# Layer-0 queries and keys in four parts with energies by token and key half, and the last value tile's low half moved in the head loop: a two-layer gated cross-attention kernel on Trainium2

## The chip, the cores and the metric

The kernel runs on the 8 cores of one Trainium2 chip. Each core has its own engines: TensorE (PE: matmuls, with its weight loads shown as PEld), VectorE (DVE), ScalarE (ACT), GpSimd (POOL) and SyncE (SP), which issues most of the DMAs. Each engine works through its own queue in order, and engines wait for one another through semaphores. The cores share no data while they run: each takes 256 of the 2048 tokens (4 batches of 512). The metric is the device time in microseconds of the slowest core.

## The reference, cut to what matters

```python
x = x + tanh(g_xattn[0]) * L0_xattn(layernorm(x), ctx)     # the first part of the change is here
x = x + tanh(g_ffn[0])   * L0_ffn(layernorm(x))            # SwiGLU, 2048 wide
x = x + tanh(g_xattn[1]) * L1_xattn(layernorm(x), ctx)     # the second part of the change is here
x = x + tanh(g_ffn[1])   * L1_ffn(layernorm(x))            # two of eight experts, and a shared one

def L0_xattn(x, ctx):                      # ctx: 512 tokens x 256
    query, key = ctx @ Wq.T + bq, ctx @ Wk.T + bk          # 512 x 128 each
    attention = softmax(query @ key.T)                     # 512 x 512 energies
    return x @ attention

def L1_xattn(x, ctx):                      # 16 heads of 128
    q, k, v = rmsnorm(x @ Wq), rmsnorm(ctx @ Wk), ctx @ Wv # by head
    return concat(softmax(q @ k.T / sqrt(128)) @ v) @ Wo
```

## The kernel before

Everything is computed in float32 quality from pairs: a value is split into a high half (rounded to the fast matmul format, written by ScalarE or VectorE) and a low half (the remainder, written by VectorE or GpSimd), and a product is the sum of high x high, low x high and high x low. Names in h and l (QKh, QKl, CTh, CTl, WAh, WAl) and the suffixes _hi and _lo are such halves. So almost each matmul result goes through the same steps: PSUM bank, high half, low half, next matmul. PS is the PSUM with its 8 banks of 512 columns.

The order of the work is written out by hand, as one program per engine: what stands in the code of an engine is its queue, and each wait is a line of it. Nothing is scheduled by a planner, but small tables give the order in which some tasks are dealt out.

**Layer-0 attention, energies.** After 13 warm-up matmuls TensorE projects the context into queries and keys. QK_PARTS lists three parts (which of query or key, which columns of the 512 tokens, which bank): all queries in bank 2, the first half of the keys in bank 3, the second half in bank 0. Each part takes six matmuls (two chunks of the context by three products). As a part is complete, a_qk_mm counts it. ScalarE writes the high half of parts 0 and 2 (L664), VectorE that of part 1 (L887, a_k_hi); VectorE then writes the three low halves (L893, a_qk_lo). The energies (L1203) of the four tiles of 128 query tokens go to banks 4 to 7: high x high by key halves, the rest over all 512 keys. As a tile is complete (a_e_mm), VectorE takes its maximum (L898), ScalarE the exponentials (L673), VectorE normalises (L904). In the meantime TensorE makes the value tiles of the later layer (L376), the first two of them in banks 0 and 1, the next two in banks 2 and 3. VectorE follows with the first layer norm's statistics, the low halves of these value tiles (L470, which set kv_free for the bank) and of the transposed attention (L908). TensorE transposes the first layer norm's tiles (L344) in banks 2 and 3, so it waits for kv_free2 and kv_free3, and multiplies with the attention (L1258); XTh and XTl are the transposed layer norm's halves (low: L360).

**Head loop of layer 1.** For each head h TensorE transposes the normalised probabilities of h (XN, L1342; two token tiles), makes the scores of h + 1, projects some queries (L138 to L140), multiplies earlier heads' outputs by Wo (out_product: L1368, L1369, L1371; OUT_FIRST lists which (head, tile) at which head) and multiplies the probabilities by the values (heads_out). VectorE writes for head h the low half of head h - 1's output (head_lo, L1043), the low halves of the transposed probabilities (probs_lo, L1037, two parts), the maxima of head h + 1 (L1015, L1021), its normalised rows (normalise, L1028, L1032), and sums for the queries' norms (L1005). ScalarE writes the high halves (L768, L797) and the exponentials (L762).

The value tiles that didn't fit earlier (GAP_FILL) are made around the loop's start. The last one, GAP_FILL[7], is made by TensorE in head 0 into bank 1. VectorE writes its low half at the start of head 1, after head_lo(0), and that frees bank 1, in which all products out_product(h, 1) are summed: the first of them, (0, 1), waits for kv_free1.

Of the kernel before, what the change touches and what calls it, by code (L numbers as in the profile page):

```python
# [14 lines left out]
P = 128  # L15
# [69 lines left out]
for _h, _late in ((9, []), (10, []), (11, []), (12, []), (13, [(8, 1), (9, 1)]), (14, [(10, 1)]), (15, [(11, 1)])):  # L85
    OUT_FIRST[_h] = [(_h - 1, 0)] + _late
OUT_EARLY, OUT_LAST = [(13, 1)], [(12, 1), (15, 0), (14, 1), (15, 1)]
# [64 lines left out]
def build(nc, x_in, ctx_in, wa_in, wkv_in, wb_in, wc_in, wd_in, cols_in, gate_in, b2_in, out):  # L152
    ctx = ExitStack()
    with ctx:
# [254 lines left out]
        def kv_tensor(pe, task):  # L409
# [5 lines left out]
            if task in (("V", 0, 2), ("V", 0, 3)):  # L415
                pe.wait_ge(a_qk_lo, 3)
# [94 lines left out]
        QK_PARTS = [(0, slice(0, S), 2), (1, slice(0, S // 2), 3), (1, slice(S // 2, S), 0)]  # L511
# [23 lines left out]
        with nc.Block() as block:  # L535
# [117 lines left out]
            def _(act):  # L653
# [7 lines left out]
                for n in (0, 2):  # L661
# [208 lines left out]
            def _(dve):  # L870
# [17 lines left out]
                for n, (j, cols, bank) in enumerate(QK_PARTS):  # L888
                    if n == 1:
                        dve.wait_ge(a_k_hi, 1)  # L890
                    else:
                        dve.wait_ge(a_qk_hi, n // 2 + 1)
# [162 lines left out]
                for h in range(H):  # L1055
                    if h:
                        head_lo(h - 1)
                    if h == 1:
                        kv_vector(dve, GAP_FILL[7])
# [5 lines left out]
                    if h + 1 < H:  # L1065
                        normalise(h + 1)
                    if h == 0:
# [96 lines left out]
            def _(pe):  # L1164
# [17 lines left out]
                for part in range(3):  # L1182
                    project(part, WAh, CTh, 0)
                pe.wait_ge(wa_lo, 1)
                for part in range(3):
                    project(part, WAl, CTh, 0)
                pe.wait_ge(ctx_lo, 1)
                for part in range(3):
                    project(part, WAh, CTl, 0)
                pe.wait_ge(ctx_hi, 2)  # L1190
                project(0, WAh, CTh, 1)
                project(0, WAl, CTh, 1)
                project(1, WAh, CTh, 1)
                project(2, WAh, CTh, 1)
                pe.wait_ge(ctx_lo, 2)
                project(0, WAh, CTl, 1).then_inc(a_qk_mm, 1)
                for part in (1, 2):
# [3 lines left out]
                def energies(t, q, k, cols):  # L1201

                    return nc.tensor.matmul(PS[:, 4 + t, cols], q[:, 0, t * P:(t + 1) * P], k[:, 1, cols],  # L1203
                                            start=q is k and cols.start == 0, stop=k is QKl)

                pe.wait_ge(a_qk_hi, 1)
                pe.wait_ge(a_k_hi, 1)
                for t in range(SC):
                    energies(t, QKh, QKh, slice(0, S // 2))
                pe.wait_ge(a_qk_hi, 2)  # L1210
                for t in range(SC):
                    energies(t, QKh, QKh, slice(S // 2, S))
                pe.wait_ge(a_qk_lo, 1)
                for t in range(3):
                    energies(t, QKl, QKh, slice(0, S))
                pe.wait_ge(a_qk_lo, 3)
                energies(0, QKh, QKl, slice(0, S)).then_inc(a_e_mm, 1)
                energies(3, QKl, QKh, slice(0, S))
                for t in range(1, SC):
# [328 lines left out]
```

## Time and profile before

| | |
|---|---|
| Time, median of 3 runs | 321.04 us (320.92 to 321.49) |
| Profiled execution: time | 321.12 us |
| Profiled execution: span of the slowest core (1) | 319.4 us (the others 318.3 to 319.3) |
| Granted TensorE clock | 1.00 on all cores |
| TensorE busy | 313.3 us, 98% |
| VectorE, ScalarE, GpSimd busy | 72%, 68%, 47% |
| DMA | 37.92 MB, mean 119 GB/s |

The span runs from the first to the last instruction of a core. Times in the rows are microseconds from the span's start. In a row of the timeline, equal instructions in a row are merged ("x18") and the second number reaches from the first one's start to the last one's end; matmuls are pipelined, so that one lasts longer than the step from its start to the next one's.

### The profile page before, as it was taken

How to read it: one execution, taken by the hardware profiler on the slowest of the kernel's cores; microseconds unless marked ns; L12 is line 12 of the kernel's file. 1: busy time of each engine (PE TensorE's matmuls, PEld its weight loads, DVE VectorE, ACT ScalarE, POOL GpSimd, SP SyncE). 2: the span in 40 equal slices, each digit the busy share in tenths (PEclk: the TensorE clock that was granted, in tenths of full speed). 3: DMA queues.
4: the chain of work that ended last, by engine and by line, in shares of the span. 5: the costliest groups of instructions: out<-in, count | busy, mean ns of one | idle time of the engine just before them, and what ended most of it. 6: DMA issues, size and time to landing. Idle time of an engine off the chain costs nothing.

```text
span 319.4 us, 5481 instructions; the slowest of 8 cores (318.3 to 319.4 us)
## 1 busy us (share of the span) xinstructions
PE 313.3 (98%) x2009; PEld 280.8 (88%) x2009; DVE 228.8 (72%) x410; ACT 216.6 (68%) x374; POOL 150.6 (47%) x110
## 2 busy tenths in 40 slices
PE   8999999999999999999999999999999989999996
PEld 8888899989989989888889999998988789899995
DVE  3698577655653754958988788888998657977654
ACT  3586776675775774668978687787776666947540
POOL 1347783295298297380734462544314543353410
PEclk9999999999999999999999999999999999999999
DMA  4822326736526526140240311303200523565701
GB/s 141 240 114 90 112 86 186 232 99 192 189 79 193 173 94 193 70 167 32 69 138 5 128 69 66 129 5 131 68 0 24 175 77 124 173 194 166 234 27 66
DMA packets 11456, 37.92 MB, mean 119 GB/s; under 512 B 1547, under 2 KB 1803, under 8 KB 11430
## 3 DMA queue, kind: packets, MB, share of 16 engines
q1 hardware_dynamic: 11286, 37.32, 36.3%
q8 instruction: 16, 0.26, 0.4%
q10 hardware_dynamic: 144, 0.26, 0.3%
q14 instruction: 10, 0.08, 0.1%
HBM read 37.05 MB, written 0.52 MB: 118 GB/s over the span
## 4 chain that ended last, share of the span: by engine, by line
PE 93%; DVE 4%; ACT 1%; issue 1%; POOL 0%; DVEq 0%
PE PS L138 20%; PE PS L140 19%; PE PS L139 19%; PE PS L376 13%; PE PS L1342 5%; PE PS L1368 2%; PE PS L424 2%; PE PS L1369 2%; PE PS L1371 2%; PE PS L1168 2%; PE PS L1258 2%; PE PS L1203 1%; DVE XN L1032 1%; PE PS L1177 1%; PE PS L1321 1%; PE PS L344 1%
## 5 line engine op out<-in xcount | busy, mean ns | idle before, releaser
L291 POOL TENSOR_TENSOR W_lo<-RAW,W_hi 128x1024 fp32r<-128x1024 f32 x37 | 90.3, 2444 | 69.7 <-ACT W_hi L286 68.2
L286 ACT ACTIVATE W_hi<-RAW 128x1024 fp32r<-128x1024 f32 x67 | 70.6, 1056 | 14.7 <-DMA RAW<-wd 7.0
L138 PE MATMUL PS<-XTh,W_hi 128*128 128x256 f32 x200 | 56.9, 285 | 0.1
L139 PE MATMUL PS<-XTl,W_hi 128*128 128x256 f32 x200 | 56.6, 283 | 0.0
L140 PE MATMUL PS<-XTh,W_lo 128*128 128x256 f32 x200 | 56.6, 283 | 0.0
L291 DVE TENSOR_TENSOR W_lo<-RAW,W_hi 128x1024 fp32r<-128x1024 f32 x30 | 40.0, 1337 | 15.8 <-ACT W_hi L286 15.5
L138 PEld LDWEIGHTS PS<-XTh,W_hi 128*128 128x128 f32 x200 | 38.3, 192 | 1.1 <-DVE XTl L360 0.5
L139 PEld LDWEIGHTS PS<-XTl,W_hi 128*128 128x128 f32 x200 | 38.3, 192 | 0.6
L140 PEld LDWEIGHTS PS<-XTh,W_lo 128*128 128x128 f32 x200 | 38.3, 192 | 0.0
L376 PE MATMUL PS<-W_hi,CTX_OR_PROBS 128*128 128x512 f32 x124 | 33.7, 396 | 0.0
L476 POOL TENSOR_TENSOR RK<-SSK,NHALF 128x4 f32<-128x4 f32 x16 | 20.2, 1263 | 24.2 <-DVE SSK L461 24.2
L762 ACT ACTIVATE PS<-PS,NB,RQ 128x512 f32<-128x512 f32 x32 | 24.0, 749 | 10.6 <-DVE NB L1021 10.6
L376 PEld LDWEIGHTS PS<-W_hi,CTX_OR_PROBS 128*128 128x128 f32 x124 | 22.3, 189 | 4.2 <-DVE KT L465 0.3
L1037 DVE TENSOR_TENSOR CTX_OR_PROBS<-PS,CTX_OR_PROBS 128x512 fp32r<-128x512 f32 x32 | 21.9, 686 | 4.3 <-ACT CTX_OR_PROBS L797 4.2
L1032 DVE TENSOR_SCALAR XN<-PS,RSUM 128x512 f32<-128x512 f32 x32 | 24.0, 751 | 1.1
L592 POOL TENSOR_TENSOR RQ<-VQ,NHALF 128x4 f32<-128x4 f32 x8 | 8.1, 1010 | 35.5 <-DVE VQ L1005 35.5
L1015 DVE TENSOR_REDUCE NMAX<-PS 128x1 f32<-128x512 f32 x32 | 21.8, 682 | 0.5 <-PE PS L140 0.5
L479 POOL TENSOR_TENSOR WORK<-WORK,RK 128x512 f32<-128x512 f32 x16 | 19.7, 1232 | 1.3
L461 DVE TENSOR_REDUCE SSK<-SQ 128x4 f32<-128x516 f32 x16 | 11.0, 690 | 12.7 <-ACT SQ L448 12.7
L797 ACT ACTIVATE CTX_OR_PROBS<-PS 128x512 fp32r<-128x512 f32 x32 | 17.4, 598 | 2.7 <-PE PS L1342 2.2
L376 PE MATMUL PS<-W_lo,CTX_OR_PROBS 128*128 128x512 f32 x62 | 19.0, 392 | 0.0
L138 PE MATMUL PS<-CTX_OR_PROBS,V 128*128 128x256 f32 x64 | 18.6, 290 | 0.0
(188 smaller groups left out, 797.4 us busy)
## 6 DMA issues: line engine op xcount, KB each, us to landing
RAW<-wb SPq DMA_DIRECT2D x24, 512.0 KB, 3.4
RAW<-wd SPq DMA_DIRECT2D x20, 512.0 KB, 3.6
RAW<-wc SPq DMA_DIRECT2D x16, 512.0 KB, 3.6
RAW<-wkv SPq DMA_DIRECT2D x7, 512.0 KB, 5.9
RAW<-wkv SPq DMA_DIRECT2D x2, 256.0 KB, 2.8
X<-x SPq DMA_DIRECT2D x2, 256.0 KB, 6.5
RAW<-wa SPq DMA_DIRECT2D x1, 256.0 KB, 4.3
RAW<-ctx_t ACTq DMA_DIRECT2D x1, 256.0 KB, 4.5
```

The lines of the kernel that those rows point to most:

```text
L138: nc.tensor.matmul(out, a_hi, b_hi, start=first, stop=False)
L139: nc.tensor.matmul(out, a_hi, b_lo, start=False, stop=False)
L140: return nc.tensor.matmul(out, a_lo, b_hi, start=False, stop=last)
L286: nc.scalar.activation(W_hi[:, i % RING, :], RAW[:, slot, :], ACT.Copy).then_inc(w_hi, 1)
L291: ops.tensor_tensor(W_lo[:, i % RING, :], RAW[:, raw_of(i)[0], :], f32(W_hi[:, i % RING, :]), ALU.subtract).then_inc(w_lo[LO_ON_VECTOR[i]], 1)
L376: last = nc.tensor.matmul(PS[:, KV_BANK[kv_at(task)], :], stationary, w[:, c * 512:(c + 1) * 512], start=c == 0 and k == 0, stop=c == CC - ...
L476: nc.gpsimd.tensor_tensor(RK[:, t, :], SSK[:, t, :], NHALF[:, 0:4], ALU.pow).then_inc(k_rms, 1)
L479: nc.gpsimd.tensor_tensor(k, k, RK[:, t, :].unsqueeze(2).to_broadcast([P, 4, HD]), ALU.mult).then_inc(k_norm, 1)
L762: nc.scalar.activation(PS[:, S_BANK + t, :], PS[:, S_BANK + t, :], ACT.Exp, bias=NB[:, t:t + 1], scale=RQ[:, h // 2 % 2, h % 2, t:t + 1], ...
L1015: nc.vector.tensor_reduce(NMAX[:, t:t + 1], PS[:, S_BANK + t, :], AX_X, ALU.max, negate=True).then_inc(c_max, 1)
L1032: nc.vector.tensor_scalar(P32[:, t, :], PS[:, S_BANK + t, :], RSUM[:, t:t + 1], None, ALU.mult).then_inc(c_nrm, 1)
L1037: nc.vector.tensor_tensor(CP[:, 1, half], PS[:, T_BANK + j, :], f32(CP[:, 0, half]), ALU.subtract).then_inc(c_t_lo, 1)
```

## The change

Layer 0: QK_PARTS has four parts now, the first and the second half of the queries and of the keys, with the banks 2, 3, 1 and 0, so that all 24 projections have 256 columns; in the second chunk the two first halves are finished first. ScalarE writes three of the high halves (parts 0, 2, 3), VectorE one high half and four low halves. The energies are issued by pairs of query tiles and by halves of the keys, with waits for each part; tiles 2 and 3 keep whole products for the low halves. The two value tiles that waited for all low halves wait for the fourth now.

Head loop: VectorE writes the low half of GAP_FILL[7] in head 1 after the normalised rows of head 2, and out_product(0, 1) is issued in head 2 ahead of that head's products. The order of the products among themselves stays.

```diff
+OUT_FIRST[1], OUT_FIRST[2] = OUT_FIRST[1][:1], OUT_FIRST[1][1:] + OUT_FIRST[2]
...
             if task in (("V", 0, 2), ("V", 0, 3)):
-                pe.wait_ge(a_qk_lo, 3)
+                pe.wait_ge(a_qk_lo, 4)
...
-        QK_PARTS = [(0, slice(0, S), 2), (1, slice(0, S // 2), 3), (1, slice(S // 2, S), 0)]
+        FRONT, BACK = slice(0, S // 2), slice(S // 2, S)
+        QK_PARTS = [(0, FRONT, 2), (1, FRONT, 3), (0, BACK, 1), (1, BACK, 0)]
...
-                for n in (0, 2):
+                for n in (0, 2, 3):
                     j, cols, bank = QK_PARTS[n]
                     act.wait_ge(a_qk_mm, n + 1)
...
-                        dve.wait_ge(a_qk_hi, n // 2 + 1)
+                        dve.wait_ge(a_qk_hi, max(n, 1))
...
                     if h:
                         head_lo(h - 1)
-                    if h == 1:
-                        kv_vector(dve, GAP_FILL[7])
                     probs_lo(h, 0)
...
                     if h + 1 < H:
                         normalise(h + 1)
+                    if h == 1:
+                        kv_vector(dve, GAP_FILL[7])
...
-                for part in range(3):
+                for part in range(4):
                     project(part, WAh, CTh, 0)
...
                 pe.wait_ge(ctx_hi, 2)
-                project(0, WAh, CTh, 1)
-                project(0, WAl, CTh, 1)
-                project(1, WAh, CTh, 1)
-                project(2, WAh, CTh, 1)
+                for part in range(2):
+                    project(part, WAh, CTh, 1)
+                    project(part, WAl, CTh, 1)
+                for part in (2, 3):
+                    project(part, WAh, CTh, 1)
                 pe.wait_ge(ctx_lo, 2)
-                project(0, WAh, CTl, 1).then_inc(a_qk_mm, 1)
-                for part in (1, 2):
+                for part in range(2):
+                    project(part, WAh, CTl, 1).then_inc(a_qk_mm, 1)
+                for part in (2, 3):
                     project(part, WAl, CTh, 1)
                     project(part, WAh, CTl, 1).then_inc(a_qk_mm, 1)
...
-                for t in range(SC):
-                    energies(t, QKh, QKh, slice(0, S // 2))
+                energies((0, 1), QKh, QKh, FRONT)
                 pe.wait_ge(a_qk_hi, 2)
-                for t in range(SC):
-                    energies(t, QKh, QKh, slice(S // 2, S))
+                energies((2, 3), QKh, QKh, FRONT)
                 pe.wait_ge(a_qk_lo, 1)
-                for t in range(3):
-                    energies(t, QKl, QKh, slice(0, S))
+                energies((0, 1), QKl, QKh, FRONT)
+                pe.wait_ge(a_qk_hi, 3)
+                energies(range(SC), QKh, QKh, BACK)
+                energies((0, 1), QKl, QKh, BACK)
+                pe.wait_ge(a_qk_lo, 2)
+                energies((0, 1), QKh, QKl, FRONT)
                 pe.wait_ge(a_qk_lo, 3)
-                energies(0, QKh, QKl, slice(0, S)).then_inc(a_e_mm, 1)
-                energies(3, QKl, QKh, slice(0, S))
-                for t in range(1, SC):
-                    energies(t, QKh, QKl, slice(0, S)).then_inc(a_e_mm, 1)
+                energies((2, 3), QKl, QKh, whole)
+                pe.wait_ge(a_qk_lo, 4)
+                energies((0, 1), QKh, QKl, BACK)
+                energies((2, 3), QKh, QKl, whole)
```

TensorE's energies, before, with the semaphores that each waits for (a_qk_hi, a_k_hi and a_qk_lo count the parts' high and low halves; KT is the memory in which queries and keys lie):

```order
14 L1203 MATMUL PS<-KT 128x256 [waits a_k_hi,a_qk_hi]
15 L1203 MATMUL PS<-KT 128x256 x3
16 L1203 MATMUL PS<-KT 128x256 [waits a_qk_hi]
17 L1203 MATMUL PS<-KT 128x256 x3
18 L1203 MATMUL PS<-KT 128x512 [waits a_qk_lo]
19 L1203 MATMUL PS<-KT 128x512 x2
20 L1203 MATMUL PS<-KT 128x512 [waits a_qk_lo]
21 L1203 MATMUL PS<-KT 128x512 x4
```

The same place after the change, from its fourth energy on (ahead of these are the three that begin tiles 0, 1 and 2):

```order
16 L1208 MATMUL PS<-KT 128x256
17 L1208 MATMUL PS<-KT 128x256 [waits a_qk_lo]
18 L1208 MATMUL PS<-KT 128x256
19 L1208 MATMUL PS<-KT 128x256 [waits a_qk_hi]
20 L1208 MATMUL PS<-KT 128x256 x5
21 L1208 MATMUL PS<-KT 128x256 [waits a_qk_lo]
22 L1208 MATMUL PS<-KT 128x256
23 L1208 MATMUL PS<-KT 128x512 [waits a_qk_lo]
24 L1208 MATMUL PS<-KT 128x512
25 L1208 MATMUL PS<-KT 128x256 [waits a_qk_lo]
26 L1208 MATMUL PS<-KT 128x256
27 L1208 MATMUL PS<-KT 128x512 x2
```

Before, tile 0 is complete with row 20, the twelfth of 16 energies; after the change tiles 0 and 1 are complete with rows 25 and 26, the 17th and 18th of 20, and tiles 2 and 3 with row 27.

VectorE in head 1, before, from the low half of head 0's output to head 2's normalised rows (KT holds head outputs here, V is the value tile, CTX_OR_PROBS the transposed probabilities, XN the normalised rows):

```order
124 L1043 TENSOR_TENSOR KT<-PS,KT 128x256 [waits c_o_hi]
125 L470 TENSOR_TENSOR V<-PS,V 128x512 [waits v_hi]
126 L1037 TENSOR_TENSOR CTX_OR_PROBS<-PS,CTX_OR_PROBS 128x512 [waits c_t_hi]
127 L1015 TENSOR_REDUCE NMAX<-PS 128x1 [waits c_s_mm]
128 L1021 TENSOR_SCALAR NB<-NMAX,RQ 128x1 [waits c_exp,c_rq,c_max]
129 L1015 TENSOR_REDUCE NMAX<-PS 128x1 [waits c_s_mm]
130 L1021 TENSOR_SCALAR NB<-NMAX,RQ 128x1 [waits c_exp,c_max]
131 L1037 TENSOR_TENSOR CTX_OR_PROBS<-PS,CTX_OR_PROBS 128x512 [waits c_t_hi]
132 L1028 RECIPROCAL RSUM<-SUMS 128x1 [waits c_exp]
133 L1032 TENSOR_SCALAR XN<-PS,RSUM 128x512 [waits c_t_mm,c_rsum]
134 L1028 RECIPROCAL RSUM<-SUMS 128x1 [waits c_exp]
135 L1032 TENSOR_SCALAR XN<-PS,RSUM 128x512 [waits c_rsum]
```

After the change, the end of the same stretch and the first of head 2:

```order
133 L1030 RECIPROCAL RSUM<-SUMS 128x1 [waits c_exp]
134 L1034 TENSOR_SCALAR XN<-PS,RSUM 128x512 [waits c_rsum]
135 L471 TENSOR_TENSOR V<-PS,V 128x512 [waits v_hi]
136 L1007 TENSOR_REDUCE VQ<-SQ_Q 128x2 [waits c_rq,c_q_pow]
137 L1045 TENSOR_TENSOR KT<-PS,KT 128x256 [waits c_o_hi]
138 L1039 TENSOR_TENSOR CTX_OR_PROBS<-PS,CTX_OR_PROBS 128x512 [waits c_t_hi]
```

The value tile's low half (row 125 before) stands behind the second scaling (row 135 after).

TensorE in head 1, before, from the products by Wo to the first of heads_out:

```order
846 L1368 MATMUL PS<-W_hi,KT 128x512 [waits kv_free0,c_o_hi,w_lo_pool]
847 L1369 MATMUL PS<-W_lo,KT 128x512
848 L1371 MATMUL PS<-W_hi,KT 128x512 [waits c_o_lo]
849 L1368 MATMUL PS<-W_hi,KT 128x512 [waits kv_free1,c_o_hi,w_lo_pool]
850 L1369 MATMUL PS<-W_lo,KT 128x512
851 L1371 MATMUL PS<-W_hi,KT 128x512 [waits c_o_lo]
852 L138 MATMUL PS<-CTX_OR_PROBS,V 128x256 [waits c_t_lo,c_o_lo]
```

After the change, the same place:

```order
852 L1378 MATMUL PS<-W_hi,KT 128x512 [waits kv_free0,c_o_hi,w_lo_pool]
853 L1379 MATMUL PS<-W_lo,KT 128x512
854 L1381 MATMUL PS<-W_hi,KT 128x512 [waits c_o_lo]
855 L139 MATMUL PS<-CTX_OR_PROBS,V 128x256 [waits c_t_lo,c_o_lo]
856 L140 MATMUL PS<-CTX_OR_PROBS,V 128x256
```

The three matmuls that wait for kv_free1 have left head 1; they stand in head 2, between the projected queries and the products (1, 0) and (1, 1).

## Rows read from the trace of the kernel before

**Rows 1.** The page: busy time by engine, and the chain that ended last

```profile
PE 313.3 (98%) x2009; PEld 280.8 (88%) x2009; DVE 228.8 (72%) x410; ACT 216.6 (68%) x374; POOL 150.6 (47%) x110
...
PE 93%; DVE 4%; ACT 1%; issue 1%; POOL 0%; DVEq 0%
```

**Rows 2.** TensorE's waits over the span: total, times, longest

```profile
PE PS L1203 <- DVE KT L887: 0.4, 1, 0.4
PE PS L1342 <- DVE XN L1032: 0.2, 1, 0.2
```

**Rows 3.** Timeline of TensorE, layer 0: start, length, instructions, [idle before <- releaser]

```profile
6.68 3.35 PE L1177 MATMUL PS<-CTX_OR_PROBS,KT 128*128 128x512 f32 x18
10.46 3.04 PE L1203 MATMUL PS<-KT 128*128 128x256 f32 x16 [0.43 <-DVE KT L887]
```

**Rows 4.** Timelines of ScalarE and VectorE there: high halves, low halves, maxima

```profile
9.59 0.69 ACT L664 ACTIVATE KT<-PS,COLS 128x512 fp32r<-128x512 f32 x1 [3.02 <-PE PS L1177]
...
10.18 0.47 ACT L664 ACTIVATE KT<-PS,COLS 128x256 fp32r<-128x256 f32 x1
...
9.84 0.48 DVE L887 TENSOR_SCALAR KT<-PS,COLS 128x256 fp32r<-128x256 f32 x1 [2.20 <-PE PS L1177]
10.31 1.53 DVE L893 SCALAR_TENSOR_TENSOR KT<-PS,COLS,KT 128x512 fp32r<-128x512 f32 x3
...
11.37 0.48 DVE L893 SCALAR_TENSOR_TENSOR KT<-PS,COLS,KT 128x256 fp32r<-128x256 f32 x1
...
12.63 2.49 DVE L898 TENSOR_REDUCE NMAX<-PS 128x1 f32<-128x512 f32 x4 [0.78 <-PE PS L1203]
```

**Rows 5.** Timeline of TensorE: five energies of 256 columns, eight products of 512

```profile
10.66 0.76 PE L1203 MATMUL PS<-KT 128*128 128x256 f32 x5
...
13.34 1.98 PE L376 MATMUL PS<-W_hi,CTX_OR_PROBS 128*128 128x512 f32 x8
```

**Rows 6.** Busy time in a stretch, and timelines of VectorE and TensorE

```profile
12.63:24.91 12.28, 12.28 (x65) 10.27 (x64) 12.07 (x25) 10.36 (x21) 4.44 (x7) 1.00 0.44 145
...
21.33 0.68 DVE L470 TENSOR_TENSOR V<-PS,V 128x512 fp32r<-128x512 f32 x1
...
22.36 0.60 PE L344 MATMUL PS<-IDENT,XN 128*128 128x128 f32 x4
```

(The first row's columns: stretch and its length, busy us with instructions of PE, PEld, DVE, ACT and POOL, granted clock, DMA share, GB/s.)

**Rows 7.** Head 2's transposes: the scaling on VectorE, weight load and matmuls

```profile
161.68 0.75 DVE L1032 TENSOR_SCALAR XN<-PS,RSUM 128x512 f32<-128x512 f32 x1
...
162.48 0.14 PEld L1342 LDWEIGHTS PS<-IDENT,XN 128*128 128x128 f32 x1 [0.26 <-DVE XN L1032]
...
162.18 0.63 PE L1342 MATMUL PS<-IDENT,XN 128*128 128x128 f32 x2
```

**Rows 8.** Timelines: XTl of tile 0, and TensorE's products with it

```profile
24.91 0.68 DVE L360 TENSOR_TENSOR XTl<-PS,XTh 128x512 fp32r<-128x512 f32 x1
...
25.96 1.18 PE L1258 MATMUL PS<-KT,XTl 128*128 128x512 f32 x4
```

**Rows 9.** Timelines of ScalarE and VectorE in head 1

```profile
156.64 0.62 ACT L797 ACTIVATE CTX_OR_PROBS<-PS 128x512 fp32r<-128x512 f32 x1
...
157.14 0.68 DVE L470 TENSOR_TENSOR V<-PS,V 128x512 fp32r<-128x512 f32 x1
...
157.74 0.68 DVE L1037 TENSOR_TENSOR CTX_OR_PROBS<-PS,CTX_OR_PROBS 128x512 fp32r<-128x512 f32 x1
...
159.31 0.75 ACT L762 ACTIVATE PS<-PS,NB,RQ 128x512 f32<-128x512 f32 x1 [0.61 <-DVE NB L1021]
```

**Rows 10.** Timeline of TensorE: out product (0, 1) and the first of heads_out

```profile
160.06 0.40 PE L1368 MATMUL PS<-W_hi,KT 128*128 128x512 f32 x1
...
160.75 0.28 PE L138 MATMUL PS<-CTX_OR_PROBS,V 128*128 128x256 f32 x1
```

**Rows 11.** Busy time from 163 to 215, and VectorE's wait in head 2

```profile
163.00:215.00 52.00, 52.00 (x358) 47.83 (x357) 44.12 (x100) 39.91 (x84) 20.85 (x11) 1.00 0.22 72
...
163.70 0.69 DVE L1037 TENSOR_TENSOR CTX_OR_PROBS<-PS,CTX_OR_PROBS 128x512 fp32r<-128x512 f32 x1 [0.48 <-ACT CTX_OR_PROBS L797]
```

More of the change, by code:

```diff
@@ L1181, in _ @@
                 pe.wait_ge(ctx_hi, 1)
-                for part in range(3):
+                for part in range(4):
                     project(part, WAh, CTh, 0)
                 pe.wait_ge(wa_lo, 1)
-                for part in range(3):
+                for part in range(4):
                     project(part, WAl, CTh, 0)
                 pe.wait_ge(ctx_lo, 1)
-                for part in range(3):
+                for part in range(4):
                     project(part, WAh, CTl, 0)
                 pe.wait_ge(ctx_hi, 2)
-                project(0, WAh, CTh, 1)
@@ L1198, in _, with energies @@
+                for part in (2, 3):
                     project(part, WAl, CTh, 1)
                     project(part, WAh, CTl, 1).then_inc(a_qk_mm, 1)
-                def energies(t, q, k, cols):
-                    return nc.tensor.matmul(PS[:, 4 + t, cols], q[:, 0, t * P:(t + 1) * P], k[:, 1, cols],
-                                            start=q is k and cols.start == 0, stop=k is QKl)
+                def energies(tiles, q, k, cols):
+                    for t in tiles:
+                        last = nc.tensor.matmul(PS[:, 4 + t, cols], q[:, 0, t * P:(t + 1) * P], k[:, 1, cols],
+                                                start=q is k and cols.start == 0, stop=k is QKl and cols.stop == S)
+                        if k is QKl and cols.stop == S:
+                            last.then_inc(a_e_mm, 1)
@@ L1206, in _ @@
+                whole = slice(0, S)
                 pe.wait_ge(a_qk_hi, 1)
                 pe.wait_ge(a_k_hi, 1)
-                for t in range(SC):
-                    energies(t, QKh, QKh, slice(0, S // 2))
+                energies((0, 1), QKh, QKh, FRONT)
                 pe.wait_ge(a_qk_hi, 2)
-                for t in range(SC):
-                    energies(t, QKh, QKh, slice(S // 2, S))
+                energies((2, 3), QKh, QKh, FRONT)
                 pe.wait_ge(a_qk_lo, 1)
-                for t in range(3):
-                    energies(t, QKl, QKh, slice(0, S))
+                energies((0, 1), QKl, QKh, FRONT)
```

## The prediction

> **What bounds the kernel now.** I read the page first: TensorE is busy for 98% of the span and carries 93% of the chain that ended last [rows 1]. So only two things can move the time: work put on TensorE's stream, and time in which it stands still. The list of TensorE's waits over the whole span comes next. It is short, and the change touches two of its entries [rows 2]: 0.4 us before the first energies of layer 0, and the wait for VectorE's normalised rows XN (L1032) in the head loop. Third come the two places in time order, with a neighbouring row for every instruction that is split or moved.
>
> The profiled execution took 321.12 us (span 319.4), 0.08 above the median of the runs, 321.04. I sum against 321.12 and take 0.08 off at the end.
>
> **Part 1, layer 0: the way to the first energies.** TensorE issues 18 projections from 6.68, is held 0.43, and starts its 16 energies at 10.46 [rows 3]. It is held by the high half of the first keys, which VectorE writes from 9.84 to 10.32; ScalarE writes that of all queries from 9.59 to 10.28 [rows 4]. Count projections in halves of 256 columns: 24 both before and after. Before, the first keys are complete after 22 halves, afterwards after 20; the first queries after 20 and 19.
>
> A half steps by 0.12 us (five in 0.76, of which the last lasts 0.28), a whole of 512 columns by 0.227 in the steady stretch (eight in 1.98, the last 0.40) [rows 5, 10], and 0.23 among the projections and energies. A split therefore costs about 0.01 and there are ten: six projections, four energies. The first six cost 0.03 ahead of the keys, so these come 2 x 0.12 - 0.03 = 0.21 earlier. The queries' first half is also shorter on ScalarE (0.47 for 0.69 [rows 4]) and ends near 9.97, so the keys stay the last: TensorE starts energies at 10.46 - 0.21 = 10.25. Four energy splits give back 0.04: the last energy is issued by 13.17 in place of 13.34, so **TensorE is 0.17 ahead**.
>
> The new waits between the energies cost nothing: ScalarE's second query half ends near 10.34 and is wanted at 10.57, the closest of them (0.15 from an end to a start, as 10.32 to 10.46 above). VectorE's four low halves cost 4 x 0.39 + 0.09 = 1.65 (each 0.48, overlapping the next by 0.09) for 1.53 before, but start 0.2 earlier and are wanted later than they are ready. The added ScalarE instruction delays the value tile's high half by less than 0.1, wanted only at 13.17.
>
> The Trainium skill, page TensorE: Matmul & The Clock Gate, section Back-to-back issue gap, speaks against the splits: it gives a sustained stream of loads and matmuls 81 ns at 128 columns and 131 at 512. Interpolated to 98 at 256, an estimate from that page, ten splits would cost 0.65. The rows above have both sizes in this kernel and disagree; by them it is 0.1.
>
> **What part 1 costs behind it.** The first softmax tile is completed later in the list. Before, its last energy starts after 8 halves and 4 wholes, 8 x 0.12 + 3 x 0.23 = 1.65 after the first starts; afterwards after 14 halves and 2 wholes, 2.14. That is 0.49 later, less 0.11 since the last is a half, less 0.21: **VectorE's first maximum starts 0.17 later**, 12.80 for 12.63. From 12.63 to 24.91 VectorE works 12.07 of 12.28 us [rows 6], the rest being 0.035 gaps between its own instructions. It has no slack, so all it does there is 0.17 later.
>
> Who waits for that? The transposes of the first layer norm (22.36 on TensorE) need bank 2, which VectorE frees with the low half of value tile 2 at 21.33 + 0.68 = 22.01 [rows 6], afterwards at 22.18. A wait ended by VectorE takes 0.05 to the weight load (162.43 to 162.48) and about 0.06 more until the stream is in step [rows 7], so the transposes can start at 22.29. TensorE would be there at 22.36 - 0.17 = 22.19. It is held 0.10 and keeps **0.07 to 0.08 of its 0.17**. The next deadline is as close: XTl of tile 0 ends at 24.91 + 0.68 = 25.59, afterwards 25.76, plus 0.11 is 25.87, and TensorE comes at 25.96 - 0.08 = 25.88 [rows 8]. From there the chain of layer norms starts from TensorE's own transposes, so the 0.08 travels on. Bounds: -0.17 if no deadline bites; +0.14 if the maximum slips by the whole 0.38 (0.24 of it is slack, 22.36 less 22.01 + 0.11).
>
> **Part 2, head 1: the moved low half and the moved product.** Before, VectorE does the last value tile's low half at 157.14 and only then the low half of head 1's probabilities at 157.74; their high half was ready on ScalarE at 156.64 + 0.62 = 157.26 [rows 9]. Without the value tile it starts at 157.29, **0.45 earlier**. Everything to the end of head 2's second normalised tile is VectorE's own chain: two maxima, a low half, two scalings. ScalarE's exponentials sit in it, but ScalarE waits 0.61 there for VectorE [rows 9]. So the tile ends at 161.98 for 162.43 [rows 7].
>
> TensorE needs that tile for the second of head 2's transposes. Before, it arrives at 162.18 and the first two take 0.63 [rows 7]; four take 0.60 without a hold [rows 6], so two 0.38: held 0.25. The out product (0, 1) has to leave head 1, since its bank is freed by the moved low half; its three matmuls take 160.75 - 160.06 = 0.69 of TensorE's stream [rows 10]. So TensorE arrives at 161.49, and the tile comes only 0.45 earlier: held 0.25 + 0.69 - 0.45 = 0.49. The three matmuls then run in head 2. That would be free only if TensorE stood still there, but from 163 to 215 it is busy 52.00 of 52.00 us [rows 11]. **Part 2 costs 0.69 - 0.45 = +0.24.** In other words, the product covered a wait in head 1, and it moves to where there is none.
>
> The moved low half itself costs nothing: it and head 1's query sums now run from 161.90 to 162.90, then head 1's output low half to 163.24, just before the high half that VectorE awaits there (it is idle 0.48 before 163.70 [rows 11], which becomes 163.25). Bounds: if VectorE's 0.45 doesn't reach TensorE, +0.69; if the hold vanishes, -0.25.
>
> **Sum.** 321.12 - 0.08 + 0.24 = 321.28; against the median, **321.2 us**. The end behind it follows TensorE, so nothing absorbs or enlarges this.
>
> **Rivals.**
> - Both parts pay in full: no softmax deadline bites (-0.17) and the hold in head 2 vanishes (-0.25), 321.04 - 0.42 = 320.6. For it: both deadlines of part 1 hang on hundredths. Against it: in head 2 the rows give TensorE 0.69 and VectorE 0.45.
> - Slower: head 2's normalised rows come no earlier, because the exponentials or maxima start by something that I took to be done. Then TensorE waits the full 0.69 and part 1 stays at -0.08: +0.61, 321.7. It decides at the end of the second scaling: if that is near 162.4, this is it. Against it: ScalarE's 0.61 of waiting.
> - The change does nothing measurable in either place: the hold before the energies only moves behind them and the product finds a wait in head 2. 321.0. Against it: no such wait is in the trace.
> - Each added matmul is dear, by half a step of 0.06 for a weight load that isn't covered: ten cost 0.6, 321.8. Against it are the half's 0.12 steps, each with its own load. The Trainium skill's gap rule, quoted above, is this mechanism.
>
> **How the numbers follow.** Forecast (320.9 to 321.5) 0.64, full gain 0.12, no earlier rows 0.12, nothing 0.10, dear splits 0.02. A measurement of this kernel tells about 0.2% (0.64 us) from no change, so faster is below 320.4 and slower above 321.7. The full gain passes 320.4 only with luck in the runs: faster 0.05. The slow rival lies at its edge: about half of it and the splits give slower 0.08. The rest, 0.87, is no change. The range takes in the bounds: 321.04 - 0.42 = 320.6 and 321.04 + 0.69 + 0.14 = 321.9.
>
> **What would show it.** Energies starting at 10.25 and ending 0.17 earlier; the first maximum at 12.80; a hold of TensorE of about 0.1 at 22.2 to 22.3; head 2's second scaling near 161.9 (with part 1's 0.08); TensorE held some 0.49 there, and the product behind it in a stretch without waits. Wrong if the hold in head 2 is not longer than before, or if TensorE reaches the feed-forward stage as late as before or later.

## The result and the profile after

The changed kernel takes 321.98 us (median of 10 runs, 321.25 to 322.95), the kernel before beside it 321.0 (10 runs). The ratio is 1.0026, with a 95% interval of 1.0015 to 1.0037: some 0.8 us slower, between 0.5 and 1.2. A second measurement gave 1.0025 (1.0011 to 1.0039). Executions in which the cores of a die run at a lower clock throughout, 17 us and more longer, are left out of all figures. The forecast was 321.2 with a range up to 321.9; the median lies 0.08 above that range, and above the 321.7 from which the prediction calls it slower.

The profiled execution took 322.04 us, with a span of 320.3 on core 7. Its page, busy time and the chain that ended last:

```profile
PE 313.9 (98%) x2019; PEld 281.0 (88%) x2019; DVE 229.4 (72%) x411; ACT 216.9 (68%) x375; POOL 150.4 (47%) x110
...
PE 87%; DVE 4%; POOL 4%; ACT 2%; issue 1%; DVEq 0%; ACTq 0%
```

Against [rows 1] there are ten more matmuls, and one more instruction each on VectorE (DVE) and on ScalarE (ACT). Remember the last one. (GpSimd's 4% belongs to this core alone. Its weight loads waited for GpSimd once, near 75.8 us, and TensorE lost 0.3 to it; the other seven cores didn't:)

```profile
75.76 0.53 PEld L425 LDWEIGHTS PS<-IDENT,WORK 128*128 128x128 f32 x5 [0.37 <-POOL WORK L480]
```

TensorE's waits, the two entries that answer to [rows 2]: who waits for whom, total, times, longest.

```profile
PE PS L1352 <- DVE XN L1034: 0.5, 2, 0.3
...
PE PS L1208 <- DVE KT L889: 0.2, 1, 0.2
```

The wait before the energies has halved, from 0.4 to 0.2, and a second one has come to the heads. The one of before belongs to head 1, not to head 2 as the prediction took it (kernel before, core 1), and it is still there; the new one of 0.27 is head 2's, shown below:

```profile
155.73 0.98 PE L1342 MATMUL PS<-IDENT,XN 128*128 128x128 f32 x7 [0.25 <-DVE XN L1032]
```

Layer 0 in the timelines of ScalarE, VectorE and TensorE, to be held against [rows 3] and [rows 4]:

```profile
9.70 1.21 ACT L666 ACTIVATE KT<-PS,COLS 128x256 fp32r<-128x256 f32 x3 [2.08 <-PE PS L1179]
...
9.82 0.49 DVE L889 TENSOR_SCALAR KT<-PS,COLS 128x256 fp32r<-128x256 f32 x1 [1.15 <-PE PS L1179]
10.23 1.65 DVE L895 SCALAR_TENSOR_TENSOR KT<-PS,COLS,KT 128x256 fp32r<-128x256 f32 x4
12.98 1.29 DVE L900 TENSOR_REDUCE NMAX<-PS 128x1 f32<-128x512 f32 x2 [1.11 <-PE PS L1208]
...
7.15 3.11 PE L1179 MATMUL PS<-CTX_OR_PROBS,KT 128*128 128x256 f32 x24
10.46 3.07 PE L1208 MATMUL PS<-KT 128*128 128x256 f32 x20 [0.20 <-DVE KT L889]
13.36 0.84 PE L377 MATMUL PS<-W_hi,CTX_OR_PROBS 128*128 128x512 f32 x3
```

This core starts its projections at 7.15 where the profiled core of before starts at 6.68, so absolute times mislead; intervals don't. From the first energy to the first maximum it is 12.98 - 10.46 = 2.52 us, before 12.63 - 10.46 = 2.17.

For all eight cores I therefore took five intervals from the timelines, between the starts of five matmuls and the end of the last one: the first projection, the first product of the value tiles (V product), the first product of the feed-forward stage, the first scores, the second of head 3's transposes, and the end. Medians over the cores, in us:

| kernel | projection, energies | layer 0 | feed-forward | heads 0 to 2 | rest | sum |
|---|---|---|---|---|---|---|
| before | 6.38 | 23.09 | 108.57 | 24.45 | 147.19 | 309.68 |
| changed | 6.21 | 23.22 | 108.86 | 24.71 | 147.18 | 310.18 |
| difference | -0.17 | +0.13 | **+0.29** | +0.26 | 0 | +0.50 |

The first, second and fourth differences are near those of the prediction (-0.17, +0.09 to 0.10, +0.24). The third was in no step of it, and it lies in a stage that the diff doesn't touch. Every core of the changed kernel has it (108.84 to 108.93, core 7 with GpSimd's 0.3 on top 109.17), none of before (108.55 to 108.62).

Where it is: the last hidden tile of the feed-forward stage. TensorE does 16 transposes of keys there and then needs that tile; ScalarE writes its high half, VectorE its low half. Before (core 1), timelines of the three engines:

```profile
126.46 0.60 ACT L717 ACTIVATE HIDDEN_OR_QUERIES<-PS 128x512 fp32r<-128x512 f32 x1 [1.69 <-PE PS L140]
...
127.09 0.69 DVE L959 TENSOR_TENSOR HIDDEN_OR_QUERIES<-PS,HIDDEN_OR_QUERIES 128x512 fp32r<-128x512 f32 x1 [2.66 <-ACT HIDDEN_OR_QUERIES L717]
...
126.20 1.91 PE L424 MATMUL PS<-IDENT,WORK 128*128 128x128 f32 x16
127.92 0.47 PE L138 MATMUL PS<-W_hi,HIDDEN_OR_QUERIES 128*128 128x512 f32 x1
```

Changed (core 7), the same:

```profile
127.20 0.60 ACT L719 ACTIVATE HIDDEN_OR_QUERIES<-PS 128x512 fp32r<-128x512 f32 x1 [1.97 <-PE PS L141]
...
127.84 0.69 DVE L961 TENSOR_TENSOR HIDDEN_OR_QUERIES<-PS,HIDDEN_OR_QUERIES 128x512 fp32r<-128x512 f32 x1 [2.94 <-ACT HIDDEN_OR_QUERIES L719]
...
126.67 1.91 PE L425 MATMUL PS<-IDENT,WORK 128*128 128x128 f32 x16
128.68 0.47 PE L139 MATMUL PS<-W_hi,HIDDEN_OR_QUERIES 128*128 128x512 f32 x1
```

ScalarE waits for the down-projection that ends as the transposes begin. Before, its high half starts 126.46 - 126.20 = 0.26 after the first transpose, in the changed kernel 127.20 - 126.67 = 0.53. Everything behind it shifts along: from the first transpose to the product it is 1.72 before and 2.01 now. What ScalarE waits for is over at the same moment in both: by the semaphore's time in the traces 0.18 after the first transpose, on all eight cores. The instruction itself starts 0.08 after that before, and 0.36 after it in the changed kernel.

Head 2, against [rows 7], [rows 9] and [rows 10]: VectorE's chain, the product (0, 0) that is left in head 1, and the transposes.

```profile
158.02 0.69 DVE L1039 TENSOR_TENSOR CTX_OR_PROBS<-PS,CTX_OR_PROBS 128x512 fp32r<-128x512 f32 x1
...
161.97 0.75 DVE L1034 TENSOR_SCALAR XN<-PS,RSUM 128x512 f32<-128x512 f32 x1
162.63 0.68 DVE L471 TENSOR_TENSOR V<-PS,V 128x512 fp32r<-128x512 f32 x1
...
160.57 0.40 PE L1381 MATMUL PS<-W_hi,KT 128*128 128x512 f32 x1
160.80 0.28 PE L139 MATMUL PS<-CTX_OR_PROBS,V 128*128 128x256 f32 x1
...
162.23 0.27 PE L1352 MATMUL PS<-IDENT,XN 128*128 128x128 f32 x1
162.77 0.98 PE L1352 MATMUL PS<-IDENT,XN 128*128 128x128 f32 x7 [0.27 <-DVE XN L1034]
```

From the first to the second transpose it is 162.77 - 162.23 = 0.54, of which some 0.11 is the transpose's own step: TensorE is held about 0.43. The stretch behind it has no room, as in [rows 11]: in 51 us TensorE is busy for 51 (columns as there).

```profile
164.00:215.00 51.00, 51.00 (x347) 46.79 (x347) 43.08 (x96) 38.34 (x79) 20.02 (x11) 1.00 0.23 74
```

### The profile page after: what moved, and what is told of

Read it like the earlier page. It is cut to its first block, busy times and chain, and to the rows that moved or that the text cites. A ratio compares the mean times of both kernels' runs of the same rounds, so it can differ in the third digit from the quotient of the medians.

```text
span 320.3 us, 5503 instructions; the slowest of 8 cores (319.1 to 320.3 us)
## 1 busy us (share of the span) xinstructions
PE 313.9 (98%) x2019; PEld 281.0 (88%) x2019; DVE 229.4 (72%) x411; ACT 216.9 (68%) x375; POOL 150.4 (47%) x110
## 4 chain that ended last, share of the span: by engine, by line
PE 87%; DVE 4%; POOL 4%; ACT 2%; issue 1%; DVEq 0%; ACTq 0%
PE PS L139 18%; PE PS L141 18%; PE PS L140 18%; PE PS L377 12%; PE PS L1352 4%; PE PS L425 2%; PE PS L1378 2%; PE PS L1379 2%; PE PS L1381 2%; PE PS L1170 2%; PE PS L1268 2%; POOL RK L477 2%; POOL WORK L480 2%; PE PS L1208 1%; PE PS L1331 1%; DVE XN L1034 1%
## 5 line engine op out<-in xcount | busy, mean ns | idle before, releaser
L1352 PE MATMUL PS<-IDENT,XN 128*128 128x128 f32 x128 | 18.1, 276 | 0.6 <-DVE XN L1034 0.5
```

Of the source, the lines that this page charges most:

```text
L1352: last = nc.tensor.transpose(PS[:, T_BANK + j, c * N + t * P:c * N + (t + 1) * P], P32[:, t, (2 * j + c) * P:(2 * j + c + 1) * P], IDENT[: ...
```

## The experiments

The rivals: the hold comes from part 1's shifted data; it comes with part 2; a longer ScalarE stream costs something anywhere; or only an odd number of added instructions does. Ratios below are against the kernel before on the same chip, with 95% intervals.

**Part 1 alone.** The changed kernel without the edit of OUT_FIRST, with the low half of the last value tile back in its old place:

```diff
-OUT_FIRST[1], OUT_FIRST[2] = OUT_FIRST[1][:1], OUT_FIRST[1][1:] + OUT_FIRST[2]
...
+                    if h == 1:
+                        kv_vector(dve, GAP_FILL[7])
                     probs_lo(h, 0)
...
-                    if h == 1:
-                        kv_vector(dve, GAP_FILL[7])
```

> Only the four-part projections and energies of layer 0; the out products and the last value tile as before. My theory of the result: about 0.05 us is gained at the start (0.17 less two holds of together about 0.1), and the one instruction that ScalarE's stream now has more costs 0.28 in the feed-forward stage, where TensorE waits at the last down-projection for the low half of the hidden tile: 321.0 - 0.05 + 0.28 = 321.2, with a hold of about 0.3 near 127 us on every core, and head 2's hold as in the kernel before (0.25). Rival A, the sum as it was predicted: -0.08, 320.9, no hold there. Rival B, the hold near 127 us comes with the move in head 1 or with the earlier arrival of data: it is not in this kernel.

Ratio 1.0012 (0.9998 to 1.0026), which is +0.39 us. Stages 6.21, 23.22, 108.87, 24.46, 147.17: +0.25 in sum, with the hold in the feed-forward stage on every core and head 2 as before. Core 1, ScalarE and TensorE:

```profile
126.19 0.61 ACT L718 ACTIVATE HIDDEN_OR_QUERIES<-PS 128x512 fp32r<-128x512 f32 x1 [1.96 <-PE PS L140]
...
125.66 1.91 PE L424 MATMUL PS<-IDENT,WORK 128*128 128x128 f32 x16
```

126.19 - 125.66 = 0.53 again. The hold belongs to part 1, and rival B falls as far as part 2 goes.

**Part 2 alone.** The kernel before with the line on OUT_FIRST added and kv_vector(dve, GAP_FILL[7]) moved behind normalise(h + 1).

> Only the moved out product and the moved low half of the last value tile; layer 0 as before. Theory: 0.69 of products moves to where TensorE has no wait, VectorE is 0.45 earlier, so +0.24, 321.25; no hold near 127 us, head 2's hold at its transposes 0.49. If instead part 2 carries most of the measured 0.83, this reads near 321.7 and something behind head 2 is longer too.

Ratio 1.0009 (0.9997 to 1.0020), +0.29 us. Stages 6.37, 23.11, 108.57, 24.70, 147.18: +0.25, all of it in the heads, and the feed-forward stage as before. Core 1's transposes show the same hold of 0.54 from the first to the second:

```profile
161.02 0.27 PE L1343 MATMUL PS<-IDENT,XN 128*128 128x128 f32 x1
161.56 0.99 PE L1343 MATMUL PS<-IDENT,XN 128*128 128x128 f32 x7 [0.27 <-DVE XN L1033]
```

**One more ScalarE instruction, nothing else.** In the kernel before, behind the high halves of layer 0's queries:

```diff
                     nc.scalar.activation(QKh[:, j, cols], PS[:, bank, cols], ACT.Identity, bias=BIAS[j]).then_inc(a_qk_hi, 1)
+                act.wait_ge(setup, 4)
+                nc.scalar.activation(WARM[:, 1:2], ONE[:, 1:2], ACT.Copy)
```

> The kernel before with one more tiny ScalarE instruction (it writes a scratch column that nobody reads) behind the high halves of layer 0's queries, and nothing else. Theory (the place of an instruction in ScalarE's stream decides which instruction bears the reload of its instruction memory): +0.28, 321.3, with TensorE held 0.3 near 127 us and the high half of the last hidden tile starting 0.3 after its wait is over, as in the changed kernel. Rival (the hold comes from part 1's earlier data or from the split energies): 0, 321.0, that high half starts within 0.06 of its wait.

Ratio 1.0014 (1.0001 to 1.0026), +0.45 us. Stages 6.37, 23.10, 108.87, 24.46, 147.16: the 0.30 is back in the feed-forward stage, on all eight cores, with no edit of the change in the kernel. Core 1:

```profile
125.82 0.61 ACT L719 ACTIVATE HIDDEN_OR_QUERIES<-PS 128x512 fp32r<-128x512 f32 x1 [1.96 <-PE PS L140]
...
125.28 1.91 PE L424 MATMUL PS<-IDENT,WORK 128*128 128x128 f32 x16
```

Again 0.54. So it takes neither part 1's data nor its matmuls.

**The changed kernel with the same instruction added**, so that its ScalarE stream is two longer than before's.

> The changed kernel with the same tiny ScalarE instruction added, so that its stream is two longer than before's. Theory: the reload falls on the instruction ahead of the last hidden high half, which waits for 8 us anyway: the hold near 127 us is gone, 322.0 - 0.28 = 321.7. Rival (part 1's data timing makes the hold): it stays, 322.0. If a longer stream of itself costs (each instruction the same), it is slower than the changed kernel, 322.2.

Ratio 1.0011 (1.0000 to 1.0022), +0.35 us. Stages 6.21, 23.22, 108.59, 24.70, 147.18: the hold is gone by making the stream longer, with part 1's data and matmuls in place. (The instruction ahead of the high half waits 1.40 there, and ScalarE is then idle for 1.68; the 8 us that I expected were wrong.) Core 1, 0.25 from transpose to high half:

```profile
125.78 0.60 ACT L721 ACTIVATE HIDDEN_OR_QUERIES<-PS 128x512 fp32r<-128x512 f32 x1 [1.68 <-PE PS L141]
...
125.53 1.91 PE L425 MATMUL PS<-IDENT,WORK 128*128 128x128 f32 x16
```

The load of instructions can be seen beside it. In the kernel before (core 1) a packet of the instruction queue q14 falls into the stretch 127.2 to 127.5, behind the high half of 126.46: queue, packets, MB, share of 16 DMA engines.

```profile
q14 instruction: 1, 0.01, 8.3%
```

With two instructions more (core 1) the one near this place falls into 123.8 to 124.1, ahead of the high half of 125.78, and most of its 1.29 us lies in ScalarE's wait:

```profile
q14 instruction: 1, 0.01, 26.8%
```

The queue's page rows don't say which engine a packet is for; that it moves with ScalarE's count is what ties it to ScalarE. Over all profiles (medians of the cores) the packet near 127 us goes to 124.4 with two instructions more, ahead of the high half on 23 of 24 cores; the one near 191 goes to 189 with one more, and does so too in the run with the instruction behind the loop, where the one near 127 stays; the one near 251 goes to 248 with two more. The other seven stay within 1.4 us. With one instruction more, the packet near 127 starts 0.65 to 2.8 us after the late high half. So that instruction doesn't wait for this packet; what the trace shows is that both belong to the same place in the stream.

**The same instruction, but behind the feed-forward loop**, in the kernel before:

```diff
+                act.wait_ge(setup, 4)
+                nc.scalar.activation(WARM[:, 1:2], ONE[:, 1:2], ACT.Copy)
                 for task in GAP_FILL[:3]:
                     kv_scalar(act, task)
```

> The kernel before with the same tiny ScalarE instruction, but behind the feed-forward stage's loop, so that all ScalarE instructions up to the last hidden high half keep their places and only those behind it move. Theory (the place of that one instruction against the reload decides): feed-forward to scores stays at 108.57 (or up to 0.05 more, if the instruction's own 0.2 of ScalarE shows), no hold near 127 us, 321.0. Rival (a longer ScalarE stream costs about 0.3 wherever it grows): 321.3, the loss then in some stage behind.

Ratio 0.9999 (0.9988 to 1.0009). Stages 6.37, 23.11, 108.57, 24.45, 147.18: nothing. A longer stream as such costs nothing; only the place counts. Core 1, 0.26 again:

```profile
125.46 0.60 ACT L717 ACTIVATE HIDDEN_OR_QUERIES<-PS 128x512 fp32r<-128x512 f32 x1 [1.69 <-PE PS L140]
...
125.20 1.91 PE L424 MATMUL PS<-IDENT,WORK 128*128 128x128 f32 x16
```

**Where else ScalarE starts late.** The traces answer the last rival. Each has some 116 ScalarE instructions with over 0.1 us of idle time ahead of them and a wait whose end can be read from a semaphore. In the kernel before none but the execution's first starts more than 0.09 us after that end. With one instruction more ahead of the loop exactly two do, on all eight cores: the last hidden high half (0.36) and one near 249 us (0.36 to 0.38). With one more behind the loop it is the second alone, and with two more a single other one near 42.7 us (0.39). If odd counts as such made an instruction late, many would be.

Counted from 0 along ScalarE's records in the trace, semaphore waits included, the late ones stand at places 59, 187 and 443, which are 128 and 256 apart, and each has a wait as a record of its own just ahead, at 58, 186 or 442. In the changed kernel (core 1) the wait of place 186 is recorded at 125.98 and the high half starts at 126.32, 0.34 later; in the kernel before wait and high half stand at 185 and 186, and it is 0.06 (126.40 to 126.46). So the places are fixed; what changes is whether one of them falls between a wait and its instruction. (Place 443 in the kernel before holds an instruction whose wait is no record of its own; it is idle for 0.31 there and isn't late.)

The instruction near 249 us in the kernel before, and with one more behind the loop (core 1):

```profile
249.29 1.06 ACT L286 ACTIVATE W_hi<-RAW 128x1024 fp32r<-128x1024 f32 x1 [0.79 <-PE PS L1371]
...
248.55 1.06 ACT L286 ACTIVATE W_hi<-RAW 128x1024 fp32r<-128x1024 f32 x1 [1.08 <-PE PS L1373]
```

And the one near 42.7 us in the changed kernel with the added instruction (core 1):

```profile
42.73 0.63 ACT L449 ACTIVATE SQ<-WORK 128x512 f32<-128x512 f32 x1 [0.43 <-DVE SSK L462]
```

Neither costs anything: the feed-forward stage, in which 42.7 lies, keeps its 108.59, and the last interval its 147.18.

**Part 1 alone with the instruction**, to see part 1 by itself (the first edit with the added one):

> Part 1 alone with the tiny ScalarE instruction that moved the reload away. Stage by stage in the middle of the eight cores: first projection to first V product 6.21 for 6.38 us, V product to feed-forward 23.22 for 23.10, feed-forward to scores 108.57, head 2 as before: -0.05 against the kernel before, no hold near 127 us. That can't be told from no change in the times; the stages decide. Rival (part 1 costs 0.2 by itself, the reload is only half of it): feed-forward to scores stays at 108.7 or more.

Ratio 1.0000 (0.9985 to 1.0014). Stages 6.21, 23.20, 108.56, 24.46, 147.14: -0.11 in sum. Of it -0.17 + 0.11 lies ahead of the feed-forward stage; the other 0.05, at the end, is no more than what the last interval varies by.

**Part 1 with the first softmax tile completed earlier**, otherwise as the run above:

```diff
-                pe.wait_ge(a_qk_lo, 3)
-                energies((2, 3), QKl, QKh, whole)
                 pe.wait_ge(a_qk_lo, 4)
                 energies((0, 1), QKh, QKl, BACK)
+                energies((2, 3), QKl, QKh, whole)
                 energies((2, 3), QKh, QKl, whole)
```

> As the run beside it, with one reordering of the energies: the last products of tiles 0 and 1 (queries by low half of the keys' back half) stand ahead of tiles 2 and 3's, so tile 0 is complete some 0.46 us earlier than in the changed kernel. Theory (what part 1 gained at the energies was given back at the first layer norm because the first softmax tile came later): the two holds of together 0.1 at the layer-norm transposes are gone, V product to feed-forward is 23.10 again, and the 0.17 is kept: -0.17 against the kernel before. Rival (the 0.12 lost there has to do with the split matmuls or another wait): that stage stays at 23.2.

Ratio 1.0004 (0.9989 to 1.0020). Stages 6.23, 23.09, 108.56, 24.46, 147.14: layer 0 has its 23.09 back, and the sum is 0.20 under before's (0.05 of it again in the last interval). Timelines of VectorE and TensorE, core 1:

```profile
12.05 1.89 DVE L901 TENSOR_REDUCE NMAX<-PS 128x1 f32<-128x512 f32 x3 [0.64 <-PE PS L1209]
...
9.99 3.07 PE L1209 MATMUL PS<-KT 128*128 128x256 f32 x20 [0.20 <-DVE KT L890]
...
21.93 0.60 PE L344 MATMUL PS<-IDENT,XN 128*128 128x128 f32 x4
```

The first maximum starts 2.06 after the first energy (2.52 in the changed kernel), and the four transposes take the 0.60 of [rows 6]. That the loss in layer 0 came from the later first softmax tile is shown. By the stages this is the best version, but 0.2 us is less than these runs can tell: its time is not told apart from before's.

**The out product moved without VectorE's low half**: of part 2 only the line on OUT_FIRST, in the kernel before.

> The kernel before with the out product (0, 1) moved to head 2, but the low half of the last value tile where it was. The working of part 2 as it was predicted: VectorE's rows are as late as before, so TensorE waits 0.25 + 0.69 at head 2's transposes, reaches them no earlier, and does the product behind them: +0.69 in the stage scores to head 3, 25.15 for 24.46; 321.7. Together with the run of part 2 alone (24.70) VectorE's move is then worth 0.45. Rival (the product's cover was smaller, and part of it was paid in head 1 before): +0.5 or less.

Ratio 1.0035 (1.0019 to 1.0050), +1.1 us. Stages 6.36, 23.11, 108.56, 25.15, 147.18: the heads take the 25.15 expected, +0.70. VectorE's second scaling and TensorE's transposes, core 1:

```profile
160.51 0.75 DVE L1033 TENSOR_SCALAR XN<-PS,RSUM 128x512 f32<-128x512 f32 x1
...
159.61 0.37 PE L139 MATMUL PS<-CTX_OR_PROBS,V 128*128 128x256 f32 x1
159.82 0.28 PE L140 MATMUL PS<-CTX_OR_PROBS,V 128*128 128x256 f32 x1
...
160.30 0.28 PE L141 MATMUL PS<-CTX_OR_PROBS,V 128*128 128x256 f32 x1
160.55 0.30 PE L1343 MATMUL PS<-IDENT,XN 128*128 128x128 f32 x1
161.31 0.98 PE L1343 MATMUL PS<-IDENT,XN 128*128 128x128 f32 x7 [0.47 <-DVE XN L1033]
```

0.76 from the first to the second transpose, so 0.65 is held there. The rest of the hold lies ahead of it: 0.13 before the first transpose (0.25 for a step of 0.12) and 0.09 in heads_out, 0.87 together, for some 0.19 before. With part 2 whole the stage has 24.70, so VectorE's move is worth 0.45.

**Both kernels once more.** The changed one:

> The changed kernel once more, beside the others. By the stages it should be 0.50 us slower than the kernel before (0.17 gained, 0.12 given back, 0.29 for the reload, 0.24 for part 2): ratio 1.0016. If it reads 1.0026 again, a third of the loss lies outside these stages (ahead of the first projection, where its cores were 0.24 later in the profile).

Ratio 1.0025 (1.0011 to 1.0039). Stages 6.21, 23.21, 108.89, 24.70, 147.16: +0.50, as in its first profile. Its projections start at 6.54 in the middle of the cores.

> The kernel before against itself: ratio 1.000. What differs from its other profile is variation and no cause: above all the time of the first projection (6.0 to 6.7 us over the cores then), the granted clock of single cores, and stretches in which a core loses more than 0.3 us anywhere. The stages should repeat to 0.03: 6.38, 23.10, 108.57, 24.46, 147.18.

Ratio 1.0005 (0.9987 to 1.0022). Stages 6.37, 23.10, 108.57, 24.45, 147.18; projections start at 5.61 to 6.68, in the middle at 6.52. So the stages repeat to 0.02 and the start doesn't: the 0.24 by which the changed kernel's first profile began later (6.65 for 6.41) is variation.

**What stays open** is the step from the +0.50 of the stages to the +0.8 of the times. The stages are those of the middle core; the time is that of the slowest. The middle core's span is 319.40 in the changed kernel's runs, in both measurements, and 318.85 in those of before: +0.55. The slowest core is often one that loses 1.5 us near 257 us. In the run of part 1 alone core 6 is such a one (columns as in [rows 6]):

```profile
255.00:257.40 2.40, 1.29 (x10) 0.91 (x8) 1.54 (x6) 1.23 (x2) 0.85 (x3) 1.00 0.55 201
257.40:259.40 2.00, 1.75 (x9) 1.43 (x10) 2.00 (x5) 1.70 (x4) 0.00 (x0) 0.79 0.00 0
259.40:262.00 2.60, 2.60 (x14) 2.60 (x13) 0.79 (x1) 0.13 (x1) 2.39 (x1) 0.51 0.24 28
```

After a stretch in which TensorE works 1.29 of 2.40 us (the last layer norm), its granted clock falls, to 0.51 in the third row, the 1.2 GHz level. This core's last interval is 148.64 for 147.17. This happens with and without the change, to a core here and there: the profiles have five such cores in four kernels, one of them the kernel before with the instruction behind the loop. By the cores' mean clocks it is 23 of 168 in 21 runs of the changed kernel, and 52 of 624 in 78 runs of the kernel before. Runs in which no core has it have medians of 321.54 (7 runs) and 321.0 (36): +0.54, the price of the stages. The stages' +0.50 is a ratio of 1.0016, which lies inside the intervals of both measurements, and over all these runs the medians differ by 0.6 (321.92 and 321.33). So the rest of the 0.8 isn't shown to be a cost. Part of it goes with the changed kernel's runs having had more such cores; whether the change makes them likelier or chance did, no run here tells.

## Why the prediction missed, step by step

- **The first energies, right.** -0.21 at the first energy and -0.17 at the last one were predicted. The first energy comes 0.20 earlier after the first projection, and the stage up to the first V product is 0.17 shorter on the middle core (6.21 for 6.38), in four kernels with part 1, and 0.15 in the fifth. The added matmuls are cheap, as the rows said; the rival of dear splits is out.
- **What comes back at the first layer norm, right in kind, somewhat small.** Predicted was a hold of 0.10 at the transposes, so that 0.07 to 0.08 is kept, and a first maximum 0.17 later on the clock. (Its "8 halves and 4 wholes" ahead of tile 0's last energy should read 3 wholes; its sum uses 3.) In the middle of the cores the maximum came 2.53 after the first energy for 2.15, and counted from the first projection 0.17 later, as predicted. The four transposes take 0.66 for 0.60 and come 0.04 later after the first V product, which is the hold of 0.10; another 0.03 is lost between them and the second tile's transposes, where the prediction had nothing (the deadline of XTl, which it names, is kept). The stage loses 0.12 to 0.13 and 0.04 to 0.05 is kept. The reordered run shows that the cause was the one named.
- **Head 2, right.** Predicted 0.45 from VectorE, 0.69 for the product, +0.24; measured 0.45, 0.70 and +0.25. The hold was predicted at 0.49 and is about 0.43; measured in the same way, the hold before was 0.19 (the second weight load at 162.48, the first transpose at 162.18 [rows 7], less 0.11) and not the 0.25 taken. Both are off by 0.06 the same way, so the difference stands.
- **The step that failed** is the sentence on the new ScalarE instruction, "The added ScalarE instruction delays the value tile's high half by less than 0.1, wanted only at 13.17", with the one that closed the sum, "so nothing absorbs or enlarges this". I priced the instruction by its own time at its own place, where the first interval shows no loss, and took the path behind it to be as it was. In fact it moved every later ScalarE instruction by one place, the last hidden high half onto place 187 and its wait onto 186, where it starts 0.28 late; at 126 us that costs 0.29 on the path that sets the end. The sum should have read -0.05 + 0.29 + 0.25 = +0.49 for +0.16.

None of the rivals is what happened. The measured ratio on 321.04 gives 321.87, so the upper end of the range, 321.9, reaches about as far as the result; but that end was made of two other losses (0.69 in head 2, 0.14 at the softmax), neither of which came. That it reaches so far is luck.

On the loading of instructions the Trainium skill has a rule, page Runtime: NRT & Kernel Launch, section Instruction fetch mechanics: an engine loads its stream in blocks through a DMA queue of its own, ahead of use, and crossing a block's edge is mostly hidden. By that rule the added instruction would cost nothing, as I had it. Here the late start of 0.28 to 0.31 costs nothing where ScalarE has slack (near 42.7 and 249 us), and 0.29 where TensorE waits for what follows, so "mostly hidden" fits this trace and "nothing" doesn't. That the delay is the load's edge itself is inferred: from how it follows the count (none, +1, +2, and +1 behind), from the places 128 and 256 apart, and from the packets that move with them. The trace shows the delay between two of ScalarE's records, and not what ScalarE does in it.

The trace of before has no such late start, so it didn't give the place of the edge. But it gave a warning: the low half starts 0.03 after the last hidden high half ends (127.06 to 127.09) and the product 0.14 after that (127.78 to 127.92), so a delay of ScalarE there reaches TensorE.

## What to carry to other kernels

An added instruction can have a second price beside its own time: all that follows on its engine moves by one place, and, as on ScalarE here, a late start of some 0.3 us moves onto another instruction, perhaps one on the path that sets the end. When a change loses time in a stage that it doesn't touch, compare intervals between the same instructions stage by stage and core by core, then add one idle instruction ahead of the place, and one behind it: that separates the place in the stream from the data. And work moved out of a wait is only free if there is a wait where it goes: here 0.69 left one and found none.

## What the runs showed of the hardware

- The start of one ScalarE instruction after its wait: 0.25 to 0.26 after the first transpose with the stream as it was, with two more or with one more behind; 0.53 to 0.54 with one more ahead. The feed-forward stage of the middle core is 0.29 to 0.32 longer with the late start, in four profiles of three kernels.
- Late starts of ScalarE stand at fixed places of its stream: of some 116 instructions behind waits, only those at the places 59, 187 and 443, with the wait's own record just ahead, start 0.36 to 0.39 after the wait's end, the others within 0.09 (all but the execution's first, twelve profiles).
- Instruction-queue packets of q14 are ten in the execution, 0.08 MB together, so 8 KB each. Three of them move with ScalarE's count; the one near this place moved from behind the high half to ahead of it when the stream grew by two.
- At the last layer norm single cores fall to the 1.2 GHz level for a few microseconds (0.51 granted in a stretch of 2.60) and lose 1.5 us, with the change and without it.
